# Attention's causal mask moved from TensorE to VectorE and GpSimd, and the maxima turned in the middle of the product with V

## The diff under test

The mask leaves TensorE for all heads but the last one's second product. VectorE adds a row mask (in `diag`, made once by GpSimd) to the scores while it takes their maximum. GpSimd writes zeros over the masked exponentials of heads 0 to 14, two affine selects of 128x256 each. `turn_m(h+1)` moves from ahead of `pv` to between its two blocks. Six pairs instead of five are divided through DRAM on GpSimd. At the kernel's start, three small VectorE operations and a copy move behind the first product of weights, and the matmul that broadcasts a scale moves behind the first matmul of a fold.

```diff
-FAR_PAIRS = H // 2 - 3
+FAR_PAIRS = H // 2 - 2
...
             row_powers(1)
+            pool.memset(row_mask, 0.0).then_inc(mask_set, 1)
+            pool.wait_ge(mask_set, 3)
+            pool.affine_select(out=row_mask[:, K - P:K], in_=row_mask[:, K - P:K], compare_op=ALU.is_ge, fill=-1e30, base=0,
+                               pattern=[[-1, P]], channel_multiplier=1).then_inc(mask_set, 1)
...
             def far_divide(pair):
...
+                pool.wait_ge(e_masked, MASKS_MADE + min(4 * pair + 20, 2 * (H - 1)))
...
-                    pool.wait_ge(att_low, 1)
+                    pool.wait_ge(att_low, max(1, pair - 3))
...
             def att_rest(g):
                 pool.wait_ge(att_high, g + 1)
-                pool.wait_ge(far_set, (2, FAR_PAIRS, FAR_PAIRS)[g])
+                pool.wait_ge(far_set, (2, 5, 6)[g])
...
+            def mask_e(h):
+                pool.wait_ge(e_set, 2 * h + 2)
+                if h >= 10:
+                    pool.wait_ge(far_set, (h - 8) // 2)
+                e = e32[h % 4]
+                for d in (e[:, 0:2 * K].rearrange("p (b t) -> p b t", b=2)[:, :, 0:P],
+                          e[:, P_AT[3]:P_AT[2] + P].rearrange("p (b t) -> p b t", b=2)):
+                    pool.affine_select(out=d, in_=d, compare_op=ALU.is_ge, fill=0.0, base=0, pattern=[[0, 2], [1, P]],
+                                       channel_multiplier=-1).then_inc(e_masked, 1)
...
             for h in range(H):
+                if h < H - 1:
+                    mask_e(h)
                 if h + 2 < H:
                     set_m(h + 2)
...
-            far_divide(FAR_PAIRS - 1)
-            att_rest(1)
-            att_rest(2)
+            for pair in range(4, FAR_PAIRS):
+                far_divide(pair)
+                att_rest(pair - 3)
...
-            dve.tensor_copy(identb, ident).then_inc(pickers_set, 1)
-            step(dve.tensor_tensor(st[:, 32:36], st[:, 121:128:2], st[:, 12:16], ALU.mult))
-            step(dve.tensor_tensor(st[:, 32:36], st[:, 32:36], st[:, 12:16], ALU.mult))
-            dve.tensor_scalar(st[:, 32:36], st[:, 32:36], EPS, None, ALU.add).then_inc(sum_in, 1)
             for c in range(C):
                 dve.wait_ge(wqk_mm, c + 1)
                 dve.scalar_tensor_tensor(wqk[:, c], ps[c][:, :], sm[:, WSLOT + c:WSLOT + c + 1], winb,
                                          ALU.mult, ALU.mult).then_inc(wqk_kept, 1)
+                if c == 0:
+                    step(dve.tensor_tensor(st[:, 32:36], st[:, 121:128:2], st[:, 12:16], ALU.mult))
+                    step(dve.tensor_tensor(st[:, 32:36], st[:, 32:36], st[:, 12:16], ALU.mult))
+                    dve.tensor_scalar(st[:, 32:36], st[:, 32:36], EPS, None, ALU.add).then_inc(sum_in, 1)
+            dve.tensor_copy(identb, ident).then_inc(pickers_set, 1)
...
-                dve.tensor_reduce(aw[:, 96 + 4 * (h % 2) + i:97 + 4 * (h % 2) + i], S_BANK[b][:, at:at + (i + 1) * P], AX.X,
-                                  ALU.max, negate=True).then_inc(s_max, 1)
+                w = (i + 1) * P
+                scores = S_BANK[b][:, at:at + w]
+                dve.tensor_tensor_reduce(out=scores, in0=scores, in1=row_mask[:, K - w:K], scale=1.0, scalar=-3e38, op0=ALU.add,
+                                         op1=ALU.max, accum_out=aw[:, 96 + 4 * (h % 2) + i:97 + 4 * (h % 2) + i]).then_inc(s_max, 1)
...
+            far_invert(FAR_PAIRS - 1)
             for pair in range(FAR_PAIRS, H // 2):
                 invert(pair)
                 divide(pair)
...
-            pe.wait_ge(diag_set, TT)
-            mm(BC[:, :], ones[:, :], diag[:, :, :].rearrange("p a b -> p (a b)")).then_inc(bc_mm, 1)
...
                 for k in range(C):
+                    if n == 0 and k == 1:
+                        pe.wait_ge(diag_set, TT)
+                        mm(BC[:, :], ones[:, :], diag[:, :, :].rearrange("p a b -> p (a b)")).then_inc(bc_mm, 1)
...
-                mm(S_BANK[b][:, at:at + w], qa_rows(h, slice(0, 96))[:, i * P:(i + 1) * P], ka[0:96, h, 0:w], True, False,
-                   skip_group_check=True)
-                mm(S_BANK[b][:, at + i * P:at + w], identb, maskb, False, True, skip_group_check=True).then_inc(s_mm, 1)
+                mm(S_BANK[b][:, at:at + w], qa_rows(h, slice(0, 96))[:, i * P:(i + 1) * P], ka[0:96, h, 0:w],
+                   skip_group_check=True).then_inc(s_mm, 1)
...
-                        mm(o, ka[:, h, b * P:(b + 1) * P], qa_rows(h, slice(0, P))[:, b * P:K], True, False, skip_group_check=True)
-                        ins = mm(o[:, 0:P], maskb, identb, False, True, skip_group_check=True)
+                        ins = mm(o, ka[:, h, b * P:(b + 1) * P], qa_rows(h, slice(0, P))[:, b * P:K], True, h < H - 1,
+                                 skip_group_check=True)
+                        if h == H - 1:
+                            ins = mm(o[:, 0:P], maskb, identb, False, True, skip_group_check=True)
...
-            def pv(pair, half):
+            def pv(pair, half, between=None):
...
+                    pe.wait_ge(e_masked, MASKS_MADE + min(4 * pair + 4, 2 * (H - 1)))
...
                 for b in ((0, 3), (1, 2))[half]:
+                    if between is not None and b in (3, 2):
+                        between()
...
-                if h + 1 < H:
+                if h == 0 or h == 1:
                     turn_m(h + 1)
-                if h >= 2:
+                elif h + 1 < H:
+                    pv(h // 2 - 1, h % 2, lambda: turn_m(h + 1))
+                else:
                     pv(h // 2 - 1, h % 2)
```

More of the change, by code:

```diff
@@ L269, in slot_kernel @@
         ROT = (rope_t[:, 0], rope_t[:, 1], pair32[0])
+        pair32.append(rope_t[:, 4])
         qkv_mm = sem("qkv_mm")
@@ L292, in slot_kernel @@
         mask_set = sem("mask_set")
+        e_masked = mask_set
+        MASKS_MADE = 4
         pool_low = sem("pool_low")
@@ L309, in slot_kernel @@
         inverses = [acc[0:64, 288 + 16 * n:304 + 16 * n] for n in range(2)]
+        row_mask = diag[:, :, :].rearrange("p a b -> p (a b)")
         whole = (slice(0, K),)
@@ L681, in set_m @@
             def set_m(h):
-                nm = aw[:, 96 + 4 * (h % 2):100 + 4 * (h % 2)]
+                top = aw[:, 96 + 4 * (h % 2):100 + 4 * (h % 2)]
                 scaled = aw[:, 104 + 4 * (h % 2):108 + 4 * (h % 2)]
@@ L686, in set_m @@
                     pool.wait_ge(far_set, (h - 10) // 2)
-                pool.tensor_scalar(qm[:, h % 4, :, 0], nm, 1 / S_MAX, None, ALU.mult).then_inc(m_parts, 1)
-                pool.tensor_scalar(scaled, nm, 1 / S_MAX, None, ALU.mult).then_inc(m_parts, 1)
+                pool.tensor_scalar(qm[:, h % 4, :, 0], top, -1 / S_MAX, None, ALU.mult).then_inc(m_parts, 1)
+                pool.tensor_scalar(scaled, top, -1 / S_MAX, None, ALU.mult).then_inc(m_parts, 1)
                 pool.wait_ge(m_parts, 2 * (h + 1))
@@ L1528, in att_rest @@
                                   ALU.subtract).then_inc(last_att_low, 1)
+            dve.wait_ge(mask_set, 4)
             for h in range(2):
```

## The computation

```python
q = _rmsnorm(_rope(q), q_norm_w)
k = _rmsnorm(_rope(k), k_norm_w)
attn = jnp.einsum('bqhd,bkhd->bhqk', q, k) * scale
causal = jnp.tril(jnp.ones((T, T), dtype=bool))
attn = jnp.where(causal[None, None], attn, -jnp.inf)
attn = jax.nn.softmax(attn, axis=-1)
out = jnp.einsum('bhqk,bkhd->bqhd', attn, v).reshape(B, T, C)
return out @ w_out.T
```

## Where the time went without the edit

| What | us |
|---|---|
| median of three runs | 1492.37 |
| the profiled execution, its time | 1491.94 |
| its span | 1490.1 |
| TensorE busy | 1465.9 (98%) |
| VectorE busy | 870.7 (58%) |
| ScalarE busy | 591.9 (40%) |
| GpSimd busy | 152.4 (10%) |
| heads of the self-attention, from about 1351 to 1400: from one head to the next | 3.06 |
| two exponentials of a head, ScalarE L1000 | 1.66 |
| 48 matmuls of `attention_out`, one row from 1400.29 | 10.53 |
| maximum of 128x512, VectorE L1498, mean | 0.692 |
| reciprocal of 64x512, VectorE L1516, mean | 3.353 |
| affine select of 128x128 bf16, GpSimd L629 | 0.294 |

### One profiled run, no edit

The page is one execution under the profiler, slowest core; times in us unless marked ns, Lnnn a source line. Parts: engine busy times, 40 slices in busy tenths (PEclk is TensorE's granted clock), DMA queues, the critical chain, the costliest instruction groups (busy, mean ns, idle before and its releaser), DMA issues.

```text
span 1490.1 us, 23481 instructions
## 1 busy us (share of the span) xinstructions
PE 1465.9 (98%) x7237; PEld 680.9 (46%) x7237; DVE 870.7 (58%) x1829; ACT 591.9 (40%) x1121; POOL 152.4 (10%) x293
## 2 busy tenths in 40 slices
PE   8999999999999999999999999999999999999999
PEld 4444444444444444444444444444444444455563
DVE  4577777777644555555555435666665555476843
ACT  5565454444322444443333223444443222157531
POOL 1111111111000100000000000000000002072400
PEclk9999999999999999999999999999999999999999
DMA  9255666666434233331112232333332122100000
GB/s 353 58 148 150 170 189 184 183 184 153 127 92 114 85 99 107 103 99 57 50 56 71 81 96 78 102 102 99 100 97 77 49 78 72 48 1 6 17 1 29
DMA packets 146823, 147.78 MB, mean 99 GB/s; under 512 B 84362, under 2 KB 84618, under 8 KB 146772
## 3 DMA queue, kind: packets, MB, share of 16 engines
q1 hardware_dynamic: 146500, 146.08, 34.0%
q0 software_dynamic: 272, 1.05, 0.2%
HBM read 105.11 MB, written 25.21 MB: 87 GB/s over the span
## 4 chain that ended last, share of the span: by engine, by line
PE 89%; DVE 5%; ACT 3%; issue 1%; DMA 1%; SPq 0%; POOL 0%; DVEq 0%; ACTq 0%; POOLq 0%
PE banks L1645 88%; DMA pn<-in_wv 1%; ACT qu L727 1%; ACT pt L736 1%; PE banks L1901 1%; PE banks L1648 0%; DVE qu L1228 0%; DVE qu L1357 0%; DVE hs L1068 0%; DVE ea L1360 0%; ACT pn L727 0%; DVE rb L1208 0%; DVE pn L1068 0%; PE banks L1935 0%; DVE ea L1232 0%
## 5 line engine op out<-in xcount | busy, mean ns | idle before, releaser
L1645 PE MATMUL banks<-qu,pt 128*128 128x512 f16 x2304 | 528.7, 379 | 3.7 <-POOL qu L583 3.1
L1645 PE MATMUL banks<-ah,pn 128*128 128x512 f16 x2304 | 528.8, 379 | 2.9 <-DVE ah L1278 2.5
L1645 PEld LDWEIGHTS banks<-ah,pn 128*128 (+1 forms) x2304 | 223.2, 98 | 281.0 <-issue 16.0
L1645 PEld LDWEIGHTS banks<-qu,pt 128*128 128x128 f16 x2304 | 225.0, 98 | 276.9 <-DVE ea L1232 4.0
L816 ACT ACTIVATE ea<-banks,st 128x512 f32<-128x512 f32 x192 | 149.3, 778 | 495.6 <-DVE st L1268 495.6
L1278 DVE SCALAR_TENSOR_TENSOR ah<-ea,st,ah 128x512 f16<-128x512 f32 x192 | 144.3, 752 | 151.6 <-ACT ah L821 151.6
L1266 DVE TENSOR_REDUCE st<-banks 128x1 f32<-128x512 f32 x192 | 132.7, 691 | 122.9 <-PE banks L1645 122.9
L1645 PE MATMUL banks<-pn 128*128 128x512 f16 (+4 forms) x760 | 174.9, 384 | 1.2 <-DMA pn<-in_wk 0.9
L821 ACT ACTIVATE ah<-ea,st 128x512 f16<-128x512 f32 x192 | 138.6, 722 | 82.1 <-DVE st L1276 81.9
L1281 DVE SCALAR_TENSOR_TENSOR acc<-ea,st,acc 128x512 f32<-128x512 f32 x192 | 143.2, 746 | 0.0
L1645 PE MATMUL banks<-hs,wr 128*128 128x512 f16 x576 | 129.0, 379 | 0.2
(11 more groups left out here) (265 smaller groups left out, 1039.6 us busy)
## 6 DMA issues: line engine op xcount, KB each, us to landing
pt<-pt_scratch SPq DMA_DIRECT2D x128, 256.0 KB, 2.6
wr<-weight_units SPq DMA_DIRECT2D x80, 256.0 KB, 2.6
cx<-in_ctx SPq DMA_DIRECT2D x64, 256.0 KB, 3.0
pt_scratch<-pt SPq DMA_DIRECT2D x64, 256.0 KB, 3.0
weight_units<-wr SPq DMA_DIRECT2D x28, 256.0 KB, 3.0
cx<-in_wqkv_t SPq DMA_DIRECT2D x24, 256.0 KB, 2.8
cx<-in_w_t SPq DMA_DIRECT2D x24, 256.0 KB, 2.7
cx<-in_w SPq DMA_DIRECT2D x24, 256.0 KB, 2.7
```

Source lines behind the costliest of these rows:

```text
L1645: return pe.matmul(o, w, r, start=start, stop=stop, **kw)
```

## Measured

New time over old: 1.0017, so close to no change.

The changed kernel takes 1493.94 us (median of 12 runs, 1492.76 to 1496.48) against 1491.38 us for the kernel before (12 runs, 1490.85 to 1493.38). The ratio is 1.0017 with a 95% interval of 1.001 to 1.0024: slower by about 2.6 us, 0.17%. The profiled executions, on which all comparisons of traces rest, have spans of 1492.3 and 1490.1 us, 2.2 us apart.

The account below looks back on a forecast made before the run. TensorE was taken to barely set the heads' pace, ahead of ScalarE's ring of 2.76 us. Terms +0.3 in the turns, -0.2, +1.4 at the tail, -0.3 at the start: about +1 us, 1493.2 us, range 1489.4 to 1496.4.

Parts of the forecast that it names:

- Removing eight mask matmuls: Heads: a mask matmul costs TensorE 0.06 us of pace, so eight fewer give back about 0.44 us of each turn.
- take it away again: Heads: maxima turned behind the first block of the product with V make alternate turns 3.19 and 2.98 us, about nothing gained.
- The feared opposite: Rival for the turning put back: TensorE waits for GpSimd, heads stay at 3.0 us or more; no chance given.
- The end loses 1.4 us: Tail: divisions of pairs 4 and 6 wait on GpSimd, VectorE's last part comes 1.5 to 2 us later; 1.4 us lost.
- The start gives back 0.3 us: Kernel's start: the new order of operations there saves 0.3 us.
- GpSimd's selects at about 0.5 us each: Heads: selects expected at about 0.5 us; at over 1 us each they would pace the heads, some 6 us more.
- gain 0.06 each: Heads: the three turns without the new order of the turned maxima gain 0.06 us each.

Follow-up runs that it names:

- three other repairs: Changed kernel with zero matmuls, maxima turned ahead of the product with V, five pairs through DRAM, and first four heads' remainder ahead of head 14's selects: 1488.75 us.

## Afterwards

### Why the prediction was right

The change made the kernel 2.6 us slower (1493.94 against 1491.38 us). The main cause is that TensorE's granted clock fell from 1.00 to 0.50, 2.4 to 1.2 GHz, for 10.2 us at the first heads of the self-attention: heads 0 to 3 took 11.59 us instead of 8.69. With twelve matmuls of zeros added there to keep TensorE busy, the clock stayed at 1.00, the stretch took 8.68 us, and the kernel took 1491.37 us, 2.6 less. The end of the attention added 1.5 us, the moves at the kernel's start gave back about 1.2, and the masks taken from TensorE, the largest part of the change, gave back almost nothing.

The forecast was no change that counts, 1493.2 us with a range of 1489.4 to 1496.4. Its steps:

- Removing eight mask matmuls gives back about 0.44 us of TensorE's pace in each head, but the turned maxima, put behind the first block of the product with V, take it away again: right. The forecast was 2.98 and 3.19 us in alternate heads, and 2.95 and 3.15 were measured (before: 3.06); ten heads took 30.70 us against 30.63. With the turning alone put back ahead of the product, they took 29.02 us. So the place of the turning ate about 1.7 us. The feared opposite, that VectorE's mask and GpSimd's zeros would make the maxima late and pace the heads, held only for tenths. With the turning put back, every second head took 2.76 us, which is ScalarE's own chain from head to head (exponentials, copy of the maxima, next product); the others took 2.95, with a wait of TensorE for GpSimd of 0.28 us.
- The end loses 1.4 us: right in size, 1.49 measured, but at most half right in its reason. The forecast put it all on the sixth pair of heads divided through DRAM. With five pairs the end was only 0.56 us shorter. The other 0.93 us fits the selects that zero head 14's masked exponentials: with five pairs they stood ahead of a remainder for which VectorE's next division waited 1.01 us. With that remainder put ahead of them, beside three other repairs, the end was 0.53 us shorter again, and VectorE still waited 0.71 us for the next remainder, which comes behind them. No run left the selects out alone, so the last 0.40 us are argued. The Trainium skill says of the queues, in "TensorE: Matmul & The Clock Gate", section "Architectural detail: the array is 16× 32×32, not 1× 128×128", that those of ScalarE and VectorE are strictly first in, first out, and so is GpSimd's for each of its cores; the trace agrees, GpSimd's instructions run in the program's order.
- The start gives back 0.3 us: the sign was right, the place was not. Those moves alone, on the kernel before, measured 1489.95 against 1491.29 us, and taken back from the changed kernel they cost 1.1 us. But up to 75 us they saved nothing: from ScalarE's first instruction, which waits for a load to land, to a copy at 75 us every trace, with the moves or without, takes 58.18 or 58.19 us. The 1.2 us came later: 0.37 us at 158 to 164 us, and 0.12 us in each of the next seven turns of the loop over the context (21.15 instead of 21.27 us), whose code the diff does not touch. All six traces of kernels with the moves show it; the kernel before and the changed kernel with the moves taken back do not. Why the loop runs faster was not found.
- GpSimd's selects at about 0.5 us each: 0.41 us measured, not a limit.
- The step that failed: the three turns of the maxima without the new order "gain 0.06 each" (by the diff there are two between heads, those of heads 0 and 1). The forecast took TensorE's clock as given, because it was full everywhere in the trace of before. With the clock held up by the zeros the first two turns did take 2.76 and 2.75 us against 2.81 and 2.82. In the changed kernel the first three cost 2.90 us more together (2.99, 3.53 and 5.07 us). In the 4.9 us ahead of the fall TensorE had been busy 71%, in the same part of the code before 82%: there was a new wait of 0.65 us for the first maxima, and the mask matmuls were gone. That filling the idle time keeps the clock up is shown; which of the two brought the fall is not.

That the sum came out near the measurement is in part luck. Two errors were opposite: a clock loss of 2.9 us not seen, and a gain at the start sized about 1 us too small. And the forecast started from 1492.37 us, the median of three runs of the kernel before; twelve runs give 1491.38. So it forecast a loss of about 1 us, and 2.6 were measured, 0.17%, just inside what counts as no change. It was right on the class of the whole, not on all of its parts.

The runs support the clock's part over more than one trace. Each run has a mean granted clock. Of 33 runs of the kernel before, 18 had 1.000 and took 1490.7 to 1491.3 us, and those at 0.997 took 1493.2 to 1493.6. None of the changed kernel's 12 runs had 1.000: the two at 0.999 took 1492.8 us, the one at 0.994 took 1496.5. With the matmuls of zeros 6 of 11 had 1.000, at 1490.9 to 1491.6 us. The kernel before can lose its clock too. Its trace does not show where, but two traces of variants of the changed kernel have a fall at about 1300 us, in code that the change leaves as it was (with the zeros, 0.79 on average from 1298 to 1306 us). With the change no run kept the full clock. How long it is lost differs: 10.2 us in the changed kernel's trace and with five pairs, 6.7 with the turning put back, 3.6 with the start as before, though TensorE's work ahead of head 2 is the same in all four.

The Trainium skill, "TensorE: Matmul & The Clock Gate", section "A second HAM failure mode: psum-queue depth-cycling", says that short idle times between groups of matmuls, if frequent, can make the clock go back and forth between half and full. The trace agrees: no idle time of TensorE ahead of the fall was longer than 0.8 us. But the kernel before has three idle times of 0.76 and 0.77 us at the same heads, and its trace keeps the full clock.

### What to carry to other kernels

Work taken from TensorE where it is only just the limit is worth at most the distance to the next engine's own chain of work from one head to the next (here 3.06 to 2.76 us a head), and an order that delays what that chain waits for gives it all back. Where matmuls are removed between short waits, look at the granted clock behind them: here cheap matmuls put into the gaps saved 2.6 us of 1494. Before a lead between two traces is put down to a change, measure it from the landing of the loads: here 0.92 of 2.15 us was a load that came earlier. On an engine that works in its program's order, put what another engine's chain waits for ahead of what has slack.

### What the runs showed of the hardware

- VectorE's add with maximum is two instructions in the trace, the pass (0.70 us for 128x512) and a read of the accumulator (0.14 us), against 0.69 us for the plain maximum; the second overlaps the pass, so the four of the first head take 1.9 us in a row, against 1.69. The Trainium skill, "VectorE: DVE Perf Modes", section "Two Vector instructions with no wait between them", says that an operation that also writes out its accumulator is two instructions, and the trace agrees.
- GpSimd's affine select of 128x256 f32 took 0.41 us, and VectorE's pass over 128 columns took 0.33 us beside them as without them.
- Four transposes of 32 rows each, put between two blocks of the product with V, ended about 0.4 us after the first of them began, as they do where they stand alone (0.40 us at 1347.52): they start 0.06 us apart, and one takes 0.22 us.
